# First four supertiles of a graph layer gather rows of x and multiply them by Wlin on TensorE; early loads and the hi/lo split reordered

**Profiler page.** One profiled execution on the slowest core, in us unless ns is written; L12 is line 12 of the kernel. 1 busy time (PEld: TensorE's weight loads), 2 busy tenths in 40 slices (PEclk: granted clock), 3 DMA queues, 4 the chain that ended last, 5 costly groups with the idle time before them and its releaser, 6 DMA issues.

```text
span 1925.2 us, 40803 instructions
## 1 busy us (share of the span) xinstructions
PE 1798.5 (93%) x11882; PEld 1271.9 (66%) x12066; DVE 1530.7 (80%) x3016; ACT 445.2 (23%) x932; POOL 1412.5 (73%) x1489
## 2 busy tenths in 40 slices
PE   2979999999999989999999999989999999999995
PEld 2656666666666666666666666666676666666664
DVE  2888888888888878888888888878888888877883
ACT  2212222122222232222222222232221222222222
POOL 4777777777777777777777777776777777776773
PEclk7989999999999999999999999999999999999998
DMA  9423333233333233323333323333332332333231
GB/s 202 152 80 83 88 91 85 81 91 86 86 92 90 81 96 87 92 80 92 91 81 90 92 80 86 91 91 87 93 90 78 87 92 80 91 92 93 81 87 40
DMA packets 99965, 174.49 MB, mean 91 GB/s; under 512 B 46017, under 2 KB 59591, under 8 KB 99783
## 3 DMA queue, kind: packets, MB, share of 16 engines
q0 software_dynamic: 47360, 97.09, 19.2%
q1 hardware_dynamic: 47020, 73.38, 13.1%
q10 hardware_dynamic: 5531, 3.35, 0.9%
HBM read 167.28 MB, written 6.49 MB: 90 GB/s over the span
## 4 chain that ended last, share of the span: by engine, by line
PE 92%; issue 3%; ACT 2%; DVE 2%; DMA 1%; SPq 1%; DVEq 0%; ACTq 0%
PE pick_ps L601 24%; PE w_ps L549 20%; PE pick_ps L603 20%; PE h_ps L560 11%; PE part_ps L578 7%; PE w_ps L547 4%; PE agg_ps L588 3%; PE pick_ps L611 1%; ACT pick_sb L482 1%; DMA bn_sb<-in_bn 1%; PE h_ps L651 1%; DVE stats L824 0%; DVE hl_y L819 0%; PE h_ps L536 0%; PE w_ps L536 0%
## 5 line engine op out<-in xcount | busy, mean ns | idle before, releaser
L407 POOL DMA_INDIRECT hl_src<-hl_table,idx_sb x1480 | 1406.3, 950 | 486.3 <-issue 425.9
L781 DVE TENSOR_SCALAR hot_ring<-src_bc,node_id 128x513 fp32r<-128x513 int32 x1617 | 1088.7, 740 | 1.5 <-issue 0.3
L601 PE MATMUL pick_ps<-hot_ring,hl_hi 128*128 128x512 f32 x1617 | 719.7, 445 | 0.0
L603 PE MATMUL pick_ps<-hot_ring,hl_lo 128*128 128x512 f32 x1617 | 640.1, 396 | 0.0
L549 PE MATMUL w_ps<-We_sb,h_sb 128*128 128x128 f32 x3224 | 427.8, 276 | 32.8 <-issue 28.0
L601 PEld LDWEIGHTS pick_ps<-hot_ring,hl_hi 128*128 128x128 f32 x1617 | 305.0, 189 | 215.3 <-DVE hot_ring L781 174.7
L549 PEld LDWEIGHTS w_ps<-We_sb,h_sb 128*128 128x128 f32 x3224 | 430.3, 194 | 11.0
L486 ACT ACTIVATE part_sb<-part_ps 128x128 f32<-128x128 f32 x403 | 111.7, 277 | 1126.2 <-PE part_ps L578 1104.1
L603 PEld LDWEIGHTS pick_ps<-hot_ring,hl_lo 128*128 128x128 f32 x1617 | 307.8, 190 | 28.8
L795 DVE TENSOR_TENSOR msg_sb<-w_ps,hl_src 128x512 f32<-128x512 f32 x403 | 274.8, 682 | 52.1 <-ACT hl_src L475 46.2
L463 ACT ACTIVATE h_sb<-h_ps,be_sb 128x512 f32<-128x512 f32 x403 | 275.8, 685 | 168.7 <-PE h_ps L560 168.7
(11 more groups left out here) (73 smaller groups left out, 249.4 us busy)
## 6 DMA issues: line engine op xcount, KB each, us to landing
rbf_sb<-in_rbfT SPq DMA_DIRECT2D x101, 512.0 KB, 3.5
hl_src<-hl_table,idx_sb POOLq DMA_INDIRECT x1480
src_bc<-picked_src SPq DMA_DIRECT2D x33, 171.0 KB
xT_sb<-in_xT SPq DMA_DIRECT2D x7, 448.0 KB, 5.8
hl_y<-in_x_rows SPq DMA_DIRECT2D x1, 3136.0 KB, 11.4
hl_table<-hl_y SPq DMA_DIRECT2D x12, 256.0 KB, 2.7
src_bc<-picked_src SPq DMA_DIRECT2D x33, 85.0 KB
idx_sb<-in_srcT SPq DMA_DIRECT2D x101, 8.0 KB
```

The lines of the kernel that those rows point to most:

```text
L407: pool.indirect_dma_start(hl_src[:, out_slot, t * H:(t + 1) * H], None, hl_table[:, :], bass.IndirectOffsetOnAxis(ap=slot_tile, axis=0)).t ...
L601: pe.matmul(pick_ps[:, 0:PICK_COLS], hl_hi[:, b * H:(b + 1) * H], hot, start=(b == 0), stop=False)
L603: pe.matmul(pick_ps[:, 0:PICK_COLS], hl_lo[:, b * H:(b + 1) * H], hot, start=False, stop=(b == NBLK - 1)).then_inc(hot_used, 1)
L781: dve.tensor_scalar(hot_ring[:, b % RING, :], src_bc[:, :, 0:PICK_ROW], node_id[:, b:b + 1], None, ALU.is_equal).then_inc(hot_ready, 1)
```

**Old kernel.**

| what | value |
|---|---|
| median of 3 runs (lowest to highest) | 1929.12 us (1928.62 to 1929.15) |
| the profiled execution: time, span | 1926.98 us, 1925.2 us |
| busy in the span: PE, PEld, DVE, ACT, POOL | 93%, 66%, 80%, 23%, 73% |
| TensorE's mean granted clock, of full speed | 0.98 |
| last copy of the first stage into `hl_y` starts (ACT) | 17.67 us |
| issue of the DMA that makes `picked_src` | 17.67 us |
| packets and bytes of DMA queue q10 in the first 110 us | 4,379, 0.13 MB |
| `fold` finished on DVE | 20.37 us |
| first gather issued on GpSimd | 30.69 us |
| PE busy from 20 to 40 us, from 60 to 100 us | 0.00, 39.36 us |

**Computes.**

```python
w = silu(rbf @ We1 + be1) @ We2 + be2            # per edge
m = w * (h[src] @ Wlin)                          # per edge, 128 columns
agg = segment_sum(m, dst, num_segments=6250)
out = silu(agg @ Wn1 + bn1) @ Wn2 + bn2
y = layernorm(x + (h + out))                     # h = x
```

**Change tried.** Supertiles 0 to 3 of the first turn ("raw") gather rows of x itself, with row numbers that VectorE computes from the edge numbers, so these gathers wait neither for the table nor for the first stage. TensorE then transposes the gathered rows, ScalarE copies the result, TensorE multiplies by Wlin, and ScalarE copies that into `hl_src`. The split into `hl_hi` and `hl_lo` is cut into four pieces, one behind the message of each raw supertile. In the first turn the picking of 49 blocks is done in supertiles 3 to 9, seven blocks each, instead of 0 to 9. The weight and bias loads move from SP's queue behind the table's stores to ScalarE's queue behind Wlin; edge numbers of chunk 0 are loaded first of all, and `dst_i`, `first_bc` and the first `rbf` ahead of the stores. `aggT` is cleared by VectorE in pieces between its copies, not by GpSimd. The copy that makes `picked_src` is cut in two: turn 0 where it was, the others behind raw supertile 3. TensorE's wait for `fold` moves ahead of the first edge product.

```diff
 RING = 7
 BATCHES = 10
+RAW = 4
...
     PER_BATCH = [NBLK // BATCHES + (i < NBLK % BATCHES) for i in range(BATCHES)]
     BATCH = [range(sum(PER_BATCH[:i]), sum(PER_BATCH[:i + 1])) for i in range(BATCHES)]
-    assert BATCHES <= BODY - 2
+    LATE = BATCHES + 1 - RAW
+    BATCH_AT_0 = [range(NBLK * i // LATE, NBLK * (i + 1) // LATE) for i in range(LATE)]
+    PIECES = [(NBLK * i // RAW * H, NBLK * (i + 1) // RAW * H) for i in range(RAW)]
+    assert BATCHES <= BODY - 2 and RAW == CHUNK and RAW < SLOTS
...
             return not (isinstance(it, int) and it == LOOPS)
+        def raw(it, j):
+            return isinstance(it, int) and it == 0 and j < RAW
+        def batch_of(it, j):
+            if isinstance(it, int) and it == 0:
+                return BATCH_AT_0[j - (RAW - 1)] if RAW - 1 <= j < BATCHES else None
+            return BATCH[j] if j < BATCHES else None
...
         @block.sync
         def _(sp):
+            sp.dma_start(idx_sb[:, 0, :], srcT[0, :, :]).then_inc(idx_loaded[0], 16)
             per = -(-NBLK // XLOADS)
...
                                  row[2 * PICK_ROW:PICK_COLS].partition_broadcast(P)).then_inc(src_loaded, 16)
+            sp.dma_start(dst_i[:, :], dstT).then_inc(dst_loaded, 16)
+            sp.dma_start(first_bc[:, :], first_dst.partition_broadcast(P)).then_inc(dst_loaded, 16)
+            sp.dma_start(rbf_sb[:, 0, :], rbfT[0, :, :]).then_inc(rbf_loaded[0], 16)
+            sp.dma_start(idx_sb[:, 1, :], srcT[1, :, :]).then_inc(idx_loaded[1], 16)
             table = hl_table.rearrange("(p b) h -> p (b h)", p=P)
             for g, (b0, b1) in enumerate(GROUPS):
                 sp.wait_ge(hl_out_act if g % 2 == 0 else hl_out_dve, g // 2 + 1)
                 sp.dma_start(table[:, b0 * H:b1 * H], hl_y[:, b0 * H:b1 * H]).then_inc(table_stored, 16)
-            load_chunk(0, 0)
-            sp.dma_start(dst_i[:, :], dstT).then_inc(dst_loaded, 16)
-            sp.dma_start(first_bc[:, :], first_dst.partition_broadcast(P)).then_inc(dst_loaded, 16)
-            for k, b in enumerate((be2, bn2)):
-                sp.dma_start(bias3[:, k, :], b.rearrange("(a h) -> a h", a=1).partition_broadcast(3))\
-                   .then_inc(biases_loaded, 16)
-            for half in range(2):
-                sp.dma_start(We1_sb[half * K:(half + 1) * K, :], We1).then_inc(weights_loaded, 16)
-            for w_sb, w in ((We2_sb, We2), (Wn1_sb, Wn1), (Wn2_sb, Wn2)):
-                sp.dma_start(w_sb[:, :], w).then_inc(weights_loaded, 16)
-            for b_sb, b in ((be1_sb, be1), (bn1_sb, bn1)):
-                sp.dma_start(b_sb[:, :], b.rearrange("(h a) -> h a", a=1)).then_inc(weights_loaded, 16)
-            for c in range(1, CHUNKS):
+            sp.dma_start(rbf_sb[:, 1, :], rbfT[1, :, :]).then_inc(rbf_loaded[1], 16)
+            for c in range(2, CHUNKS):
                 load_chunk(c, c)
-            sp.wait_ge(picks_stored, 16)
+            sp.wait_ge(pick0_stored, 16)
             load_picks(0)
             sp.wait_ge(table_stored, 16 * NGRP)
-            sp.wait_ge(split_done, 1)
+            sp.wait_ge(split_done, RAW)
             sp.dma_start(hl_y[:, :], x_rows).then_inc(x_loaded, 16)
...
             pool.iota(diff_i[:, :], [[-1, P]], base=0, channel_multiplier=1).then_inc(consts_made, 1)
             pool.iota(node_i[:, :], [[1, NBLK]], base=0, channel_multiplier=NBLK).then_inc(consts_made, 1)
-            pool.memset(aggT[:, :], 0.0).then_inc(consts_made, 1)
-            pool.wait_ge(table_stored, 16 * NGRP)
+            pool.wait_ge(raw_idx_ready, 1)
             rows_used = pool.alloc_register("rows_used")
             pool.reg_mov(rows_used, 0)
             loads2 = pool.alloc_register("loads2")
             pool.reg_mov(loads2, 0)
-            def gather(slot_tile, out_slot, t, done):
+            x_table = x_rows.rearrange("p (b h) -> (p b) h", h=H)
+            def gather(slot_tile, out_slot, t, done, table=hl_table):
                 pool.indirect_dma_start(
-                    hl_src[:, out_slot, t * H:(t + 1) * H], None, hl_table[:, :],
+                    hl_src[:, out_slot, t * H:(t + 1) * H], None, table[:, :],
                     bass.IndirectOffsetOnAxis(ap=slot_tile, axis=0)).then_inc(done, 16)
             def step(it, j):
                 slot = (j // CHUNK) % CHUNKS
+                if raw(it, j):
+                    for t in range(TILES):
+                        gather(raw_idx[:, 2, j * TILES + t:j * TILES + t + 1], j, t, gathered[j], x_table)
+                    return
                 if j % CHUNK == 0:
+                    pool.wait_ge(table_stored, 16 * NGRP)
                     pool.wait_ge(idx_loaded[slot], it * 16 + 16)
...
         def _(act):
             act.dma_start(Wlin_sb[:, :], Wlin).then_inc(wlin_loaded, 16)
+            for half in range(2):
+                act.dma_start(We1_sb[half * K:(half + 1) * K, :], We1).then_inc(weights_loaded, 16)
+            act.dma_start(We2_sb[:, :], We2).then_inc(weights_loaded, 16)
+            for b_sb, b in ((be1_sb, be1), (bn1_sb, bn1)):
+                act.dma_start(b_sb[:, :], b.rearrange("(h a) -> h a", a=1)).then_inc(weights_loaded, 16)
+            for k, b in enumerate((be2, bn2)):
+                act.dma_start(bias3[:, k, :], b.rearrange("(a h) -> a h", a=1).partition_broadcast(3))\
+                   .then_inc(biases_loaded, 16)
+            for w_sb, w in ((Wn1_sb, Wn1), (Wn2_sb, Wn2)):
+                act.dma_start(w_sb[:, :], w).then_inc(weights_loaded, 16)
...
             picks = srcT[0:LOOPS * CHUNKS, :, :].rearrange("(i q) e c -> i q e c", q=CHUNKS)
             col = PICK % CHUNK * TILES
-            act.dma_start(picked_src.rearrange("i (e g) -> i e g", g=PICK_TILES),
-                          picks[:, PICK // CHUNK, :, col:col + PICK_TILES]).then_inc(picks_stored, 16)
+            picked = picked_src.rearrange("i (e g) -> i e g", g=PICK_TILES)
+            act.dma_start(picked[0, :, :], picks[0, PICK // CHUNK, :, col:col + PICK_TILES]).then_inc(pick0_stored, 16)
             act.wait_ge(hl_out_act, (NGRP + 1) // 2)
             act.wait_ge(hl_out_dve, NGRP // 2)
-            act.activation(hl_hi[:, :], hl_y[:, :], ACT.Copy).then_inc(hi_ready, 1)
             act.wait_ge(weights_loaded, 16 * WEIGHT_LOADS)
...
                 if to_come(it, j) > 2:
                     silu(it, j + 2)
+                if raw(it, j):
+                    act.wait_ge(raw_turned, j + 1)
+                    act.activation(pick_sb[:, :], pick_ps[:, :], ACT.Copy).then_inc(raw_copied, 1)
+                    act.wait_ge(raw_ready, j + 1)
+                    act.activation(hl_src[:, j, :], pick_ps[:, :], ACT.Copy).then_inc(raw_placed, 1)
                 if j == BATCHES and picking(it):
...
                     act.wait_ge(agg_ready, n - 1)
                 act.activation(part_sb[:, j % 2, :], part_ps, ACT.Copy).then_inc(part_copied, 1)
+                if raw(it, j):
+                    c0, c1 = PIECES[j]
+                    act.activation(hl_hi[:, c0:c1], hl_y[:, c0:c1], ACT.Copy).then_inc(hi_ready, 1)
+                    if j == RAW - 1:
+                        act.dma_start(picked[1:LOOPS, :, :],
+                                      picks[1:LOOPS, PICK // CHUNK, :, col:col + PICK_TILES]).then_inc(picks_stored, 16)
...
                                      xT_sb[:, b * P:(b + 1) * P], Wlin_sb[:, :], start=True, stop=True)
                 last.then_inc(hl_ready, 1)
+            pe.wait_ge(fold_ready, 1)
             pe.wait_ge(weights_loaded, 16 * WEIGHT_LOADS)
...
                   .then_inc(agg_ready, 1)
-            def pick_blocks(it, batch):
-                if batch == 0:
+            def raw_rows(j):
+                pe.wait_ge(gathered[j], 16 * TILES)
+                for t in range(TILES):
+                    last = pe.transpose(pick_ps[:, t * H:(t + 1) * H], hl_src[:, j, t * H:(t + 1) * H], ident[:, :])
+                last.then_inc(raw_turned, 1)
+                pe.wait_ge(raw_copied, j + 1)
+                for t in range(TILES):
+                    last = pe.matmul(pick_ps[:, t * H:(t + 1) * H], pick_sb[:, t * P:(t + 1) * P], Wlin_sb[:, :],
+                                     start=True, stop=True)
+                last.then_inc(raw_ready, 1)
+            def pick_blocks(it, blocks):
+                if blocks[0] == 0:
                     if at_first(it, 0, 1):
-                        pe.wait_ge(split_done, 1)
+                        pe.wait_ge(split_done, RAW)
                     else:
                         pe.wait_ge(pick_placed, it)
-                for b in BATCH[batch]:
+                for b in blocks:
                     hot = hot_ring[:, b % RING, 0:PICK_COLS]
...
                 if left_over > 1:
                     second_product(it, j + 1)
-                if picking(it) and 1 <= j <= BATCHES:
-                    pick_blocks(it, j - 1)
+                if picking(it) and j and batch_of(it, j - 1):
+                    pick_blocks(it, batch_of(it, j - 1))
```

(44 more changed lines are left out.)

**Forecast.** The chain up to the first pick copy was taken to decide: a start 22.5 us earlier, then raw steps of 6 us, 4 us for hl_lo and 41 us picking, copy near 103 against 105.25; about 2 us gained, 1927 us (1920 to 1936).

**Effect.** New time over old: 1.0024, so close to no change.

The changed kernel takes 1934.05 us (median of 9 runs, 1931.84 to 1938.33) against 1928.79 us of the kernel before on the same chips (median of 9, 1927.55 to 1932.80). The ratio is 1.0024, with a 95% interval of 1.0015 to 1.0032: slower by about 4.6 us by the ratio, 5.3 us by the medians. The profiled execution took 1932.75 us with a span of 1930.9 us, 5.7 us more than before.

A forecast was written before the change was run, and what follows sets the result against it.

The forecast's parts named there:

- first edge product: At the kernel's start: it waits for VectorE's bias operations, which end near 26 us, instead of a bias load landing at 48.8.
- first message ends: First raw supertile: after turn, copy, multiply and copy, its message ends near 40 us; before, the first message was at 55.60.
- one raw step: Each of four raw supertiles: turn 0.76, copy 0.61, multiply about 0.9, copy 0.61, handshakes, message 0.68, other products; 6 us.
- fourth message ends: End of the four raw supertiles, with no picking done meanwhile: near 58 us.
- last piece of `hl_lo`, to the first one-hot block: Between the raw supertiles and the picking: 4 us for the last piece of the split.
- seven steps with seven blocks each: Picking of all 49 blocks after the raw supertiles: about 5.8 us a step, 41 us for seven steps.
- first pick copy: Where the chain copies the picked columns: near 103 us against 105.25, about 2 us gained.
- The early start: Small loads issued ahead of the tiny rows for picked_src: bias operations end near 26 us, 22.5 us earlier.
- The way to lose that was named, a low clock in the raw steps: If gappy raw steps stay at the low clock, each takes about 9 us, time 1936 us; chance of slower overall 0.23.
- Moving the split had little to gain at the first message: Before the change, the first message, at 55.60 us, was said to wait behind the 6.69 us subtraction that makes hl_lo.
- That most of the early start is given back: Up to the first pick copy: most of the 22.5 us is given back, leaving about 2 us gained.
- That nothing changes behind the first pick copy: Behind the first pick copy, at 105.25 us before: the loop of 33 turns is untouched by the change.

**Why the prediction was wrong.**

The prediction said slightly faster, 1927 us, by a sum of stages up to the first pick copy; the kernel became slower, 1934.05 against 1928.79 us (ratio 1.0024). One term of the sum was too small: the raw supertile, put at 6 us and measured at 8.23. The main cause of that is a chain of waits through the pieces of the split, worth 4.73 us in three raw steps; with that chain cut the ratio was 0.9986.

| step | predicted | measured in the changed kernel |
|---|---|---|
| first edge product | near 26 us | 26.92 us |
| first message ends | near 40 us | 41.12 us |
| one raw step | 6 us | 8.23 us (24.69 for three) |
| fourth message ends | near 58 us | 65.81 us |
| last piece of `hl_lo`, to the first one-hot block | 4 us | 4.58 us |
| seven steps with seven blocks each | 41 us | 41.25 us (70.39 to 111.64) |
| first pick copy | near 103 us | 111.64 us |

- **The early start was right.** The small loads no longer hold the first product. It starts 21.9 us earlier (26.92 against 48.8 us), when VectorE has made the bias rows.
- **The raw step was wrong, and it is the main cause of the loss.** The prediction added the detour's operations and gave the pieces of the split no time in a step. They are in its way: on VectorE the addition of an older window into `aggT` (0.18 us) stands behind the supertile's piece of `hl_lo` (1.76 us), that piece waits for ScalarE's `hl_hi` (1.48 us), the next window sum on TensorE waits for the addition, and the raw rows stand behind the sum. TensorE idles 3.02 us there in the fourth raw supertile. With the addition put ahead of the piece of `hl_lo`, and nothing else changed, the three steps took 18.57 us instead of 24.69, the first pick copy came at 104.77 us and the kernel took 1927.62 us, at a ratio to before of 0.9986 (0.9977 to 0.9996). So in these runs the order of two operations on VectorE made the difference between a small gain and the loss. The steps one by one:

| kernel | first step | second | third |
|---|---|---|---|
| changed kernel | 5.96 us | 8.65 us | 10.08 us |
| addition ahead of the piece of `hl_lo` | 5.97 us | 6.67 us | 5.93 us |
| raw rows ahead of the window sum | 5.98 us | 9.12 us | 5.93 us |
| clock kept up by useless matmuls | 5.97 us | 8.45 us | 8.88 us |

- **The 6 us were right for a step without the chain.** The first step, which has no older window to add, took 5.96 to 5.98 us in all four kernels.
- **The way to lose that was named, a low clock in the raw steps, was real but the smaller part.** The prediction gave it steps of 9 us and 1936 us; that 8.23 and 1934 us came out near them is mostly luck, for the chain did most of it. The granted clock fell from 1.00 to 0.5, the lower of its two levels (1.2 and 2.4 GHz): from 47 to 50 us it was 0.54, after 3 us in which TensorE had been busy for 1.16. What makes it fall stays open, for from 38 to 41 us TensorE was also busy for 1.16, and the clock was 1.00 in the 3 us behind. With matmuls of no use that kept the clock at 1.00, the three steps still took 23.30 us; the clock is 1.4 us of the 24.69, and 0.95 us of the first pick copy (110.69 against 111.64). That kernel took 1931.15 us, at a ratio of 1.0008 (0.9998 to 1.0018), but in its profiled execution 2.64 us of the gain is a shorter idle stretch near the end (told below), which nothing ties to the clock. With the clock up and the chain cut the steps took 18.57 us; so 4.73 us are the chain's. With the raw rows put ahead of the window sum, which cuts the same chain on TensorE, one of the three steps still ran at the lower clock and took 9.12 us, and the kernel took 1930.34 us, level with before.
- **Moving the split had little to gain at the first message.** The prediction read the first message of before as waiting for the 6.69 us subtraction. That ended at 55.49 us, but the product that the message also needs ended only at 55.32 us (53.41 and 1.91, in TensorE's timeline of before below). In the changed kernel VectorE idled 11.64 us ahead of its first message. With the early loads but no raw supertiles, the whole subtraction ran from 28.55 to 35.24 us, and the first product still came at 26.98 us. A split made whole in that idle time, ahead of the raw supertiles, wasn't tried.

```profile
53.41 1.91 PE L549 MATMUL w_ps<-We_sb,h_sb 128*128 128x128 f32 x8 [2.51 <-ACT h_sb L463]
```

- **That most of the early start is given back was right.** Even with the chain cut, the three steps without picking cost 18.57 us and the 49 blocks crowd into seven supertiles, so that 21.9 us of earlier start leave a first pick copy only 0.48 us earlier (104.77 against 105.25), where 2 us were forecast. A step of seven blocks took 5.89 us, near the 5.8 forecast, though the two rows cited for it give 6.3: 4.97 for five and two more at 0.67.
- **That nothing changes behind the first pick copy was wrong.** The distance to the kernel before shrinks from 6.39 us at the first to 3.40 us at the last pick copy, 1.61 us of it in one stretch where the kernel before ran at a clock of 0.66 and the changed one at 1.00. Then it grows to 5.7 us at the end, by 2.57 us of a longer idle stretch of TensorE ahead of the node stage (6.66 against 4.09 us). That stretch was also long with the addition moved (6.92 us) and with the raw rows ahead of the window sum (6.68), and short with the clock kept up (4.02) and without raw supertiles (3.99), in one profiled execution each. So the chain does not set it, and what does stays open. With the addition moved, the last pick copy was 2.56 us ahead of before, and the span 0.2 us longer.
- **The raw gathers were not spare.** With the early loads but no raw supertiles, the kernel took 1933.42 us, at a ratio of 1.0012: the first message waited for the table's gathers until 46.23 us, and a later one waited 15.9 us for its rows while the second part of `picked_src` was copied. In the changed kernel TensorE was busy 9.84 of 10 us in each of the three windows from 80 to 110 us, so no cost of that copy shows there.

**What to carry to other kernels.**

When work is put into a loop's step, draw each engine's queue in order and ask of every small operation behind it who waits for that one: a 0.18 us addition behind a 1.76 us piece cost 4.73 us in two steps, because another engine's queue stood behind it. A detour's price can be more than the sum of its operations: look for the longest cycle through the queues that it joins. When two runs differ in the clock as well as in the edit, look for a third that holds one of them. A large early gain ahead of a loop is worth what the stages after it leave of it, so price the crowded stage as well as the emptied one.

**What was not expected of the hardware.**

- A GpSimd gather that came during VectorE's subtraction of two SBUF operands took 6.25 us instead of 0.94, and ended 0.82 us behind the subtraction (36.06 against 35.24 us), in the run with the early loads alone. In the kernel before, one took 6.42 us beside the same subtraction and also ended 0.82 us behind it (56.31 against 55.49 us). The Trainium skill, "SBUF — State Buffer", section "SBUF: two separate sides", says that VectorE, in an operation with two SBUF inputs, and a GpSimd operation that reads SBUF hold a shared port pair exclusively, so that the one that comes second fully blocks; the trace agrees for these gathers, which came second.
- The second part of `picked_src` is small and slow. From 55 to 95 us, in the run with the early loads alone, its queue (q10) took 31.9% of the 16 engines, and the queue of larger loads (q1) 3.5% for more bytes (packets, MB, share):

```profile
q10 hardware_dynamic: 4112, 0.07, 31.9%
q1 hardware_dynamic: 288, 0.53, 3.5%
```

By estimate from the first row, 0.319 x 16 x 40 us / 4,112 is about 50 ns of an engine for some 16 bytes. The Trainium skill, "DMA: Bandwidth & Descriptors", section "Specifications", asks for at least 512 B a transfer for line rate; the trace agrees that far smaller ones are poor (0.07 MB in the 31.9%).
